# Accumulating stores that wait for each other only where the table of tiles asks for it, and an earlier weight load

**Profile.** The page is one execution under the profiler, slowest core; times in us unless marked ns, Lnnn a source line. Parts: engine busy times, 40 slices in busy tenths (PEclk is TensorE's granted clock), DMA queues, the critical chain, the costliest instruction groups (busy, mean ns, idle before and its releaser), DMA issues.

```text
span 945.6 us, 14857 instructions
## 1 busy us (share of the span) xinstructions
PE 812.3 (86%) x4216; PEld 620.7 (66%) x4217; DVE 499.7 (53%) x1314; ACT 352.0 (37%) x676; POOL 320.8 (34%) x344
## 2 busy tenths in 40 slices
PE   4786999999998864979999999998398999998771
PEld 2453666666665532868888888887277887887661
DVE  2663776776766341664433443433855665665441
ACT  3223657566665632323323323332622222222210
POOL 3001022211202102067571570760025655663354
PEclk9786999999999975999999999999689999999996
DMA  8963557466474203941330321213624655664443
GB/s 154 253 168 111 164 168 204 143 189 190 135 233 150 86 5 130 315 149 52 120 95 20 119 89 58 81 62 108 101 56 75 103 94 89 101 103 73 69 65 39
DMA packets 106615, 111.54 MB, mean 118 GB/s; under 512 B 34910, under 2 KB 85454, under 8 KB 106574
## 3 DMA queue, kind: packets, MB, share of 16 engines
q1 hardware_dynamic: 84600, 91.19, 33.5%
q0 software_dynamic: 16640, 18.95, 12.5%
q10 hardware_dynamic: 5333, 0.90, 0.6%
HBM read 57.48 MB, written 53.21 MB: 117 GB/s over the span
## 4 chain that ended last, share of the span: by engine, by line
PE 29%; DMA 16%; DVE 7%; issue 5%; POOLq 2%; ACT 2%; POOL 0%; DVEq 0%; ACTq 0%
DMA out_dram<-ys,tile_homes 16%; PE bank L1679 9%; PE bank L1680 8%; PE bank L1681 8%; DVE w_lo L1608 1%; PE bank L1752 1%; DVE x_sb L1594 1%; POOLq L1358 1%; DVE act_s L1564 1%; ACT act_hi L1404 1%; PE bank L1760 1%; ACT act_s L1402 1%; DVE act_lo L1567 0%; PE bank L1729 0%; PE bank L1745 0%
## 5 line engine op out<-in xcount | busy, mean ns | idle before, releaser
L1368 POOL DMA_INDIRECT out_dram<-ys,tile_homes x80 | 124.5, 1557 | 175.4 <-DVE ys L1635 106.9
L861 DVE TENSOR_REDUCE mx<-S 128x2 f32<-128x308 f32 x256 | 107.4, 470 | 45.4 <-PE S L1036 44.1
L1679 PE MATMUL bank<-xT_hi,s_hi 128*128 128x512 f32 x256 | 101.9, 398 | 4.9 <-DVE act_s L1564 4.9
L1680 PE MATMUL bank<-xT_lo,s_hi 128*128 128x512 f32 x256 | 101.3, 396 | 0.0
L1681 PE MATMUL bank<-xT_hi,s_lo 128*128 128x512 f32 x256 | 100.3, 392 | 0.0
L1564 DVE TENSOR_TENSOR act_s<-act_s,bank 128x512 f32<-128x512 f32 x64 | 44.0, 687 | 105.0 <-ACT act_s L1402 104.9
L1679 PE MATMUL bank<-w_hi,xsT_hi 128*128 x160 | 71.0, 444 | 31.5 <-DVE xsT_lo L1615 31.5
L693 ACT ACTIVATE probs<-S 128x512 f32<-128x512 f32 x160 | 89.9, 600 | 15.3 <-PE S L1048 7.7
L1342 POOL DMA_INDIRECT slots_x<-w,idx x64 | 65.8, 1027 | 77.1 <-DMA w<-xn_rows 55.6
L1402 ACT ACTIVATE act_s<-bank 128x512 f32<-128x512 f32 x64 | 38.3, 598 | 124.9 <-PE bank L1681 124.9
L1752 PE MATMUL bank<-w,hidT 128*128 x320 | 82.5, 380 | 0.6 <-issue 0.4
(11 more groups left out here) (210 smaller groups left out, 1586.8 us busy)
## 6 DMA issues: line engine op xcount, KB each, us to landing
q_st<-query_rows SPq DMA_DIRECT2D x48, 256.0 KB, 4.3
slots_x<-zeros SPq DMA_DIRECT2D x40, 256.0 KB, 4.4
xs<-slots_x SPq DMA_DIRECT2D x80, 128.0 KB
w<-in_L_ffn_routed_w_dram SPq DMA_DIRECT2D x4, 1792.0 KB, 17.2
x_sb<-in_x_dram SPq DMA_DIRECT2D x8, 512.0 KB, 5.8
query_rows<-qh SPq DMA_DIRECT2D x16, 256.0 KB, 2.0
query_rows<-ql SPq DMA_DIRECT2D x16, 256.0 KB, 2.0
xn_rows<-xn2c SPq DMA_DIRECT2D x8, 512.0 KB, 5.5
```

The source lines that it names most:

```text
L861: v.reduce_max(mx[:, t, :, p], bank(q, kind, u)[:, 0:2 * SK].rearrange("p (k i) -> p i k", i=2), AX).then_inc(sa_read, 1)
L1368: pool.indirect_dma_start(out=out_rows, out_offset=bass.IndirectOffsetOnAxis(ap=tile_home[i], axis=0), in_=ys[i][:], in_offset=None, compu ...
L1679: mm(out_, lhs_hi, rhs_hi, start=start, stop=False)
L1680: mm(out_, lhs_hi, rhs_lo, start=False, stop=False)
```

**Timings so far.**

- time, median of three runs: 943.85 us
- profiled execution: its own time, span: 947.25 us, 945.6 us
- TensorE busy, matmuls: 812.3 us (86%)
- VectorE, ScalarE, GpSimd busy: 499.7, 352.0, 320.8 us
- adding stores (L1368): 80, GpSimd busy 124.5 us with them, 3.9 us from issue to landing (median)
- chain that ended last: PE, DMA, DVE: 29%, 16%, 7% of the span

**Computes.**

```python
x = x + tanh(g_xattn[0]) * xattn(layernorm(x), ctx, wq, ..., bo)      # 16 heads of 16
y = layernorm(x)
shared = (silu(y @ sw1) * (y @ sw2)) @ sw3                            # hidden size 1024
scores = sigmoid(y @ router_w)
top_idx = top_k(scores + expert_bias, 2)                              # 2 of 16 experts a token
routed = sum over e of gate_e * ((silu(y @ w1[e]) * (y @ w2[e])) @ w3[e])   # hidden size 256
x = x + tanh(g_ffn[0]) * (shared + routed)
```

**Modification.** The table `tile_wait` holds, for each tile, the count that the store before it must have reached. It now asks for a landed predecessor at the first tile of an expert, and at the second tile of an expert that has two; the other tiles get a count that was reached earlier. Tiles 1 to 5 read the table as the others do, and tile 79 has no entry of its own any more. So that the counts are positive from tile 1 on, all four store semaphores start at 16, raised by four small DMAs to a DRAM scratch named `ticks`. The sync queue issues the load of the first experts' up-weights ahead of the base store of chunk 6, and that store keeps its place behind the last up-projection of the shared stage. On VectorE, `keep_free` and `keep_spare`, which copy TensorE's small results out, move from experts 4 and 6 of the split to 10 and 13.

```diff
--- before.py
+++ after.py
@@ -1122,7 +1122,7 @@
         scratch = w3[:, 0:LATE].rearrange("p e r d -> p (e r d)")
         assert TILES * E + 5 * N <= LATE * NR * D
         tile_cmp = scratch[0:1, 0:TILES * E].rearrange("p (t e) -> p t e", e=E)
-        inner = scratch[0:1, 0:TILES]
+        alone = scratch[0:1, 0:TILES - 1]
         at = TILES * E
         total, upto = (scratch[:, at + i * N:at + (i + 1) * N].rearrange("p (e t) -> p e t", e=E) for i in range(2))
         zero_row = scratch[:, at + 2 * N:at + 3 * N]
@@ -1131,6 +1131,7 @@
 
         hid = [sb(f"hid{i}", [P, D]) for i in range(2)]
 
+        ticks = nc.dram_tensor("ticks", [YS, QUAD], F32, kind="Internal").ap()
         ys = [over("before", 0, "ys0", [P, D]), sb("ys1", [P, D])]
         ys += [over("x_sb", (i + 1) * D, f"ys{2 + i}", [P, D]) for i in range(YS - 2)]
 
@@ -1145,7 +1146,7 @@
         tile_f, tile_e = sb("tile_f", [1, TILES]), sb("tile_e", [1, TILES], I32)
 
 
-        landed, same = over("hid0", 0, "landed", [1, TILES + YS]), over("hid1", 0, "same", [1, TILES])
+        landed, same = over("hid0", 0, "landed", [1, TILES + YS]), over("hid1", 0, "same", [1, TILES + 1])
         tile_wait = sb("tile_wait", [1, TILES], I32)
 
 
@@ -1268,12 +1269,13 @@
 
                         sp.wait_ge(rows_placed[i], j * N_SCATTER)
                         sp.dma_start(rows[i], xn2_rows[:, chunk_tiles(j * 2 + i), :]).then_inc(rows_loaded[i], 16)
-                for c in range(NCH - 3, NCH - 1):
-                    sp.wait_ge(h_done, HT * (c + 2))
-                    store_base(c)
+                sp.wait_ge(h_done, HT * (NCH - 1))
+                store_base(NCH - 3)
                 for i in range(2):
                     sp.wait_ge(rows_placed[i], NCH // 2 * N_SCATTER)
                 load_w12(slice(0, EARLY))
+                sp.wait_ge(h_done, HT * NCH)
+                store_base(NCH - 2)
 
                 def load_tile(t, i):
                     after(sp, xs_turned, t - 1)
@@ -1291,7 +1293,7 @@
                              ).then_inc(homes_loaded, 16)
                 run_tiles(sp, 2, TILES, load_tile)
                 for i in range(YS):
-                    sp.wait_ge(ys_stored[i], 16 * (TILES // YS))
+                    sp.wait_ge(ys_stored[i], 16 * (TILES // YS) + 16)
 
             @block.gpsimd
             def _(pool):
@@ -1310,7 +1312,7 @@
                 const(g.iota(iota_p[:], pattern=[[P, MAX_TILES]], base=0, channel_multiplier=0, **fl))
                 const(g.iota(iota_t[:], pattern=[[1, TILES]], base=0, channel_multiplier=0, **fl))
                 const(g.iota(landed[:].rearrange("p (n i) -> p n i", i=YS), pattern=[[16, TILES // YS + 1], [0, YS]],
-                             base=0, channel_multiplier=0, **fl))
+                             base=16, channel_multiplier=0, **fl))
                 const(g.iota(tile_nr[:], pattern=[[1, TILES]], base=0, channel_multiplier=0, **fl))
                 const(g.iota(nr_p[:], pattern=[[0, E]], base=0, channel_multiplier=1, **fl))
                 const(g.iota(place_nr[:], pattern=[[1, P]], base=0, channel_multiplier=0, **fl))
@@ -1353,16 +1355,14 @@
                 def store_tile(t, i):
 
 
-                    first = isinstance(t, int) and t < YS + 2
-                    if not first:
-                        prior = pool.value_load(tile_wait[0:1, bass.ds(t, 1)], min_val=16, max_val=16 * (TILES // YS))
+                    if not isinstance(t, int) or t >= 1:
+                        prior = pool.value_load(tile_wait[0:1, bass.ds(t, 1)], min_val=16, max_val=16 * (TILES // YS) + 16)
                     pool.wait_ge(home_ready, t + 1)
                     pool.wait_ge(ys_ready, t + 1)
-                    if first and t >= 1:
-                        pool.wait_ge(ys_stored[(t - 1) % YS], 16 * ((t - 1) // YS + 1))
-                    if not first:
-                        pool.wait_ge(ys_stored[(i - 2) % YS], (t - 2 - (i - 2) % YS) * (16 // YS) + 16)
+                    if not isinstance(t, int) or t >= 2:
+                        pool.wait_ge(ys_stored[(i - 2) % YS], (t - 2 - (i - 2) % YS) * (16 // YS) + 32)
                         pool.sem_inc(pool_holds, 1)
+                    if not isinstance(t, int) or t >= 1:
                         pool.wait_ge(ys_stored[(i - 1) % YS], prior)
                     pool.sem_inc(pool_holds, 1)
                     pool.indirect_dma_start(
@@ -1370,6 +1370,11 @@
                         in_=ys[i][:], in_offset=None, compute_op=ALU.add).then_inc(ys_stored[i], 16)
 
                 pool.wait_ge(tiles_ready, 1)
+
+                for i in range(YS):
+                    pool.dma_start(ticks[i:i + 1, :], ident[0:1, 0:QUAD]).then_inc(ys_stored[i], 16)
+                for i in range(YS):
+                    pool.wait_ge(ys_stored[i], 16)
                 pool.wait_ge(base_stored, 16 * NCH)
                 for t in range(YS + 2):
                     store_tile(t, t % YS)
@@ -1497,10 +1502,11 @@
                     then(v.reduce_sum(tile_f[:], tile_cmp[:], AX))
                     then(v.tensor_scalar(tile_e[:], tile_f[:], float(E - 1), None, ALU.min))
 
+                    then(v.memset(same[:], 0.0))
                     then(v.tensor_tensor(same[:, 1:TILES], tile_f[:, 1:TILES], tile_f[:, 0:TILES - 1], ALU.is_equal))
-                    then(v.memset(inner[:, TILES - 1:TILES], 0.0))
-                    then(v.tensor_tensor(inner[:, 1:TILES - 1], same[:, 1:TILES - 1], same[:, 2:TILES], ALU.mult))
-                    then(v.scalar_tensor_tensor(tile_wait[:, 1:TILES], inner[:, 1:TILES], -16.0, landed[:, YS:YS + TILES - 1],
+                    then(v.tensor_tensor(alone[:], same[:, 0:TILES - 1], same[:, 2:TILES + 1], ALU.max))
+                    then(v.tensor_tensor(alone[:], alone[:], same[:, 1:TILES], ALU.mult))
+                    then(v.scalar_tensor_tensor(tile_wait[:, 1:TILES], alone[:], -16.0, landed[:, YS:YS + TILES - 1],
                                                 ALU.mult, ALU.add))
                     then(v.tensor_copy(first[:, 0:E], pad_e[:]))
                     then(v.tensor_copy(first[:, E:E + 1], end_e[:, E - 1:E]))
@@ -1600,9 +1606,9 @@
                 for n, e in enumerate(split_order):
                     if n == 2:
                         add_outputs(NCH - 1)
-                    if n == 4:
+                    if n == 10:
                         keep_free()
-                    if n == 6:
+                    if n == 13:
                         keep_spare()
                     dve.wait_ge(w12_hi_ready, n + 1)
                     v.tensor_tensor(w12_lo[:, e], w12[:, e], w12_hi[:, e].bitcast(F32), ALU.subtract
@@ -1630,7 +1636,7 @@
                     if isinstance(t, int) and t < YS:
                         pass
                     else:
-                        dve.wait_ge(ys_stored[i], (t - i) * (16 // YS))
+                        dve.wait_ge(ys_stored[i], (t - i) * (16 // YS) + 16)
                     v.tensor_copy(tile_home[i], home_at[:, bass.ds(t, 1)]).then_inc(home_ready, 1)
                     v.tensor_scalar(ys[i][:], bank[6 + i % 2][:, 0:D], gates_in[:, bass.ds(t, 1), 1], None, ALU.mult
                                     ).then_inc(ys_ready, 1)
```

**Forecast.** The prediction took the hand-over from shared to routed experts and the queue of accumulating stores after it to decide the time; 9 + 10 + 6 = 25 us off 943.85 us gave 919 us, range 911 to 927.

**Effect.** Run time went down by 2.2%.

The changed kernel takes 922.79 us, median of four runs (921.47 to 924.27); the kernel before took 943.95 us on the same chip. The ratio is 0.9776 with a 95% interval of 0.9756 to 0.9797, so the time fell by 21.2 us.

What follows compares the result with a forecast made beforehand.

Steps and rivals of the forecast that it cites:

- The hand-over: From shared to routed experts: ScalarE's 5.26 us wait for weights and VectorE's 4.12 us for free places go, about 9 us.
- The count of serial stores: Among the 16 stores from 849.50 to 912.06 us: 11 serial steps before, about 7 under the new rule.
- That stretch: The 16 stores from 849.50 to 912.06 us: from 62.6 to 52 us, still waiting for stores, about 10 us gained.
- The first five waits: First five serial steps of the tile stage: part of a 5 to 6 us gain, partly hidden by TensorE's lead.
- two near 765 to 790 us: Two more serial store steps in the tile stage: part of the same 5 to 6 us gain.
- the last store's wait: Forced wait of the last store in the tile stage: part of the same 5 to 6 us gain.
- The sum of 25 us: Whole kernel: 9 + 10 + 6 = 25 us off 943.85 us, so 919 us.
- The way to lose: Accumulating stores: more in flight land later, 0.7 us more per pair, 28 us over 40 pairs, 947 us; chance of slower 0.03.

**Why the prediction was right, and where its sum was off.**

**The main cause.** The kernel fell from 943.95 to 922.79 us because two kinds of waiting left the path to the end. About 12 us are the waits between adding stores: with the new rule of waits alone the kernel took 931.55 us. About 8 us are the hand-over from the shared to the routed experts: with the earlier weight load and the later copies alone it took 936.22 us. The two act in different stretches and add to 20.0 of the 21.2 us.

**The hand-over was forecast at about 9 us, as ScalarE's 5.26 us of waiting for weights plus VectorE's 4.12 us for the free places.** Right, in size and in mechanism. From the last shared matmul to the first routed one the traces show 29.24 us before and 19.67 after. VectorE's first split came 5.36 us earlier against the end of the shared stage, and from that split to the first routed matmul it took 4.21 us less. With only the copies put back the hand-over was 23.15 us, with only the load put back 24.40 us, so the load is the larger half. These two make 8.2 of the 9.6 us because each wait came back shorter than it had been: that of VectorE's copy of the free places was 3.37 us instead of 4.12, ScalarE's for the load 4.62 instead of 5.26. What starts earlier here reaches the end whole: with the hand-over alone changed, the stretch from the first routed matmul to the end was 257.2 us against 258.8. The queue of stores, which waits in the last part of this stretch, did not eat the gain; its own first store had also moved forward.

**The count of serial stores was read from the gaps between store issues: 11 of the 16 steps from store 54 to store 70, and 7 under the new rule.** A serial store waits until the one just before it has landed, an inner one only for the one two before. Right; the experts' tile counts for this input, 1, 2, 3, 4 and 3 in that stretch behind one of 27, give the same tiles.

**That stretch was to fall from 62.6 to 52 us, as seven serial steps of 4.65 us and nine others of 2.2 us; it took 54.96 us.** This term was mis-sized, 7.6 us of gain where 10 were forecast. The seven serial steps took 33.6 us, 4.8 each; four of them in a row, for three experts of one, two and three tiles, ran at 4.7 to 5.2 us. The five steps that were inner ones before as well took 10.5 us, 2.1 each, about as forecast. The four that the new rule freed fell from 18.7 to 10.9 us, so to 2.7 each and not to 2.2: store 55 came 2.70 us behind the one before it, TensorE's own pace. What remains there is set by stores: TensorE still lost 2.3 and 2.0 us in the two windows of 20 us from 860 to 900 us. In the first of these the granted clock was 0.91, with 0.62 from 864 to 868 us, so TensorE was for a while at the lower of its levels (1.2 and 2.4 GHz). With the load put back alone the clock was 1.00 in that window and the stretch took 54.90 us, so the clock does not explain the missing gain.

**The first five waits, two near 765 to 790 us and the last store's wait were to give 5 to 6 us more, partly hidden by TensorE's lead.** In the two traces they gave 8.7 us: 5.1 up to store 24, 2.1 from there to store 54 and 1.5 behind store 70. So one term was too large and the other too small, and that the tile stage fell by 258.8 - 242.5 = 16.3 us where 16 were forecast is luck. It also rests on one execution of the kernel before, which took 947.25 us, 3.3 above the median: from the trace with the hand-over alone changed the fall is 14.7 us, and by medians the new rule of waits alone gave 12.3 us.

That early waits are partly hidden is right. With the first five put back, the tile stage grew by 2.1 us and the time by 0.8, which is within the scatter: store 5 was 9.5 us late, and most of that was made up by the inner stores behind it. The last tiles' waits carry the rest: put back, they cost 8.2 us of time and 10.5 us of the tile stage, 7.8 of it from store 54 to store 70. The two sum to 12.6 us of the tile stage, less than the 16.3 or 14.7; they cost more together than apart. Most of the difference lies between stores 24 and 54. There the first five alone took 2.1 us off, as the queue caught up, and the last tiles alone added 1.7 us; with both, before and with the hand-over alone changed, it was 1.2 to 2.1 us longer than in the changed kernel. The catching up is gone when tiles 25 and 28 wait as well; no run takes these two waits apart from the other last tiles.

**The sum of 25 us gave 919 us; measured were 922.8.** The terms add to 25.8 us in the two traces, but that execution of before lay 3.3 us above its median, and 2.2 us came back ahead of the hand-over: the shared stage ended that much later, and 2.1 us of it were there already at the first matmul behind the attention, up to which both kernels run the same instructions but for the value of one constant. The savings were read from this one trace and taken off a median. By medians the two parts are 7.7 and 12.3 us.

**The way to lose, that more stores in flight land later each, did not happen:** the median from issue to landing went from 3.9 to 4.0 us. The four small DMAs were issued at 641.2 to 642.8 us, 46 us ahead of the first adding store, and are not in the chain that ended last. The table reads, 0.3 us each, are in it, with about 10 us before and 3 us after; those of tiles 1 to 5, which are new, are not.

The nine waits that stay can't simply go, or not all of them. The Trainium skill (DMA: Bandwidth & Descriptors, section Rules for kernel authors) states that an accumulating DMA reads its destination and writes it later, and that another write landing in between is lost, so the later one has to wait for the earlier one's semaphore. Two experts share tokens, two tiles of one expert do not. That covers the waits at the first tile of an expert. It does not cover store 58, the second tile of an expert that has two, and says nothing of store 69, the first empty tile. No run here took any of the nine away, so the trace shows only their price, 4.5 to 5.2 us a step against TensorE's 2.7 us a tile.

**What to carry to other kernels.**

Where transfers queue behind each other's landing, read from the gaps between issues which steps are serial and match them with the data's structure; then relax the rule where the data cannot conflict. Expect a gain mainly where serial steps come close together and nothing behind them gives the queue time to catch up: five in a row at the start cost 2.1 us in the end, with some 50 tiles behind them, nearly all of two long experts; seven at experts' ends cost 10.5, of which 7.8 fell among the short experts near the end. A step that is freed falls to the pace of what feeds it (2.7 us here), not to the shortest gap in the trace. At a hand-over between stages look for loads that sit behind a store in an in-order queue, and for copies placed ahead of work that could cover their wait. Take the saving as the difference of one stage in the traces, from more than one trace of a rule where it is small, and expect the medians to show it only to within the scatter of the other stages.

**What the runs showed of the hardware.**

The same attention stage does not last the same from execution to execution: the first matmul behind it started 372.5 to 376.7 us into the span in eight traces of kernels that run the same instructions up to there but for the value of one constant, while the hand-over repeated to 0.01 us in four of them (19.67, 19.67, 19.68, 19.68). The tile stage lies between: 241.95 to 243.53 us in four traces of the new rule. So a change of 2 us is seen in a stage that repeats, and not in a few times of the whole.

TensorE's clock shows in the hand-over. The 32 matmuls that the copy of the free places waits for took 6.03 us before, behind 7.90 us of idle time, and 5.27 us after, behind 2.53 us, as these rows show, the first from before:

```profile
665.45 6.03 PE L1760 MATMUL bank<-left,row_of 128*17 128x128 f32 x32 [7.90 <-issue]
...
662.33 5.27 PE L1766 MATMUL bank<-left,row_of 128*17 128x128 f32 x32 [2.53 <-issue]
```

The granted clock was 0.50, the lower of the two levels, from 663 to 669 us before; after it was 0.56 from 663 to 666 us and 1.00, the upper level, from 666 to 669 us. With only the copies put back these matmuls took 5.28 us, which accounts for the 0.75 us by which the copy waited less there than before.

One store lands late: store 71, of an empty tile, took 5.45 us after the change where its neighbours took 3.8, as these rows of the chain of waits after show (start, duration, what the path went through):

```profile
888.08 3.96 DMA out_dram<-ys,tile_homes
...
893.02 5.45 DMA out_dram<-ys,tile_homes
...
899.52 3.80 DMA out_dram<-ys,tile_homes
```

Store 73 then waits for it by the rule of two tiles, 4.64 us behind store 72. The gap at the same place is 4.07 to 4.64 us in seven of the eight traces and 2.87 us in the one with the hand-over alone changed, so the delay is not tied to the new rule; why this store is slow stays open.
